# Heads product of a pre-norm attention block in array tiles of 64 rows by 32 columns, with its waits placed ahead of the product before it

### Which function is being tuned?

```python
def attn(x):                      # x is already layer-normed
    q = x @ Wq + bq                               # 512 -> 16 heads x 32
    kv = (x @ Wdown + bdown) @ Wup + bup          # 512 -> 128 -> 16 x (32 + 32)
    k, v = split(kv)
    att = softmax(einsum('bthd,btgd->bthg', q, k) / sqrt(32))   # 16 x 16 for each token
    return einsum('bthg,btgd->bthd', att, v).reshape(B, T, D) @ Wout + bout

def ffn(x):                       # x is already layer-normed
    s = x @ Win + bin_                            # 512 -> 64
    h = relu(s[..., None] * W1 + b1)              # 64 x 16
    g = einsum('btmh,mh->btm', h, W2) + b2        # 64
    return g @ Wout2 + bout2                      # 64 -> 512

x = x + attn(layernorm(x))
x = x + ffn(layernorm(x))
```

### What does the change do?

The heads product contracts 64 rows instead of 128: `p_diag` has two diagonal places instead of four, and each token group's lower and upper 64 rows are two matmuls that write to different banks (bank 6 for the lower, 7 for the upper) instead of one. There are 128 matmuls of 64 moving columns for each block instead of 64 of 128. A bank now holds both token tiles of one half, so VectorE waits for both before it transposes either. The waits of the heads product and of the next scores are issued ahead of the last matmul of the feed-forward output product (where there is one); the semaphore increment at the start of the scores, which nobody waited for, is gone.

```diff
@@ -130,7 +130,7 @@
         p_sum = sb("p_sum", [P, TILES, QUAD * R])
         p_rsum = sb("p_rsum", [P, TILES, QUAD * R])
         pT = sb("pT", [P, 2, TILES, QUAD, PAIRS, H])
-        p_diag = sb("p_diag", [P, C, 2, TILES, QUAD, PAIRS, H])
+        p_diag = sb("p_diag", [P, ROW_TILES, 2, TILES, QUAD, PAIRS, H])
         o_tok = sb("o_tok", [P, TILES, H, DH])
         oT = [sb(f"oT_{n}", [P, KC, TOK], F32R) for n in ("hi", "lo")]
         x1 = sb("x1", [P, TILES, D])
@@ -203,7 +203,6 @@
         v_done = sem("v_done")
         v_turned = sem("v_turned")
         v_ready = sem("v_ready")
-        scores_begun = sem("scores_begun")
         s_done = sem("s_done")
         s_maxed = sem("s_maxed")
         s_centered = sem("s_centered")
@@ -309,7 +308,7 @@
                     for c in range(C):
                         for odd in range(2):
                             rows = slice(32 * c + H * odd, 32 * c + H * odd + H)
-                            sp.dma_start(p_diag[rows, c, odd].rearrange("p t q r h -> p (t q r h)"),
+                            sp.dma_start(p_diag[rows, c % ROW_TILES, odd].rearrange("p t q r h -> p (t q r h)"),
                                          pT[rows, odd].rearrange("p t q r h -> p (t q r h)")).then_inc(pdiag_in, 16)
 
                 if live(s):
@@ -735,10 +734,10 @@
 
             def turn_outputs(b):
 
-                for t in range(TILES):
-                    wait_half(o_done, b, t)
-                    nc.vector.transpose(o_tok[:, t], ps[:, BANK_O + t, :].rearrange("p (j h) -> p h j", h=H)
-                                        ).then_inc(o_turned, 1)
+                wait_block(dve, o_done, ROW_TILES, b)
+                for t in range(TILES):
+                    nc.vector.transpose(o_tok[:, t], ps[:, BANK_O:BANK_O + 2, TOK * t:TOK * t + TOK].rearrange(
+                        "p a (j h) -> p h a j", h=H)).then_inc(o_turned, 1)
 
             def latent_lo(b):
 
@@ -886,12 +885,14 @@
                 wait_bank(pe, (k_turned, TILES, b - 1))
                 transposes(xn, BANK_XT, xT_done)
 
-            def scores(b):
+            def scores_waits(b):
 
                 wait_block(pe, q_ready, 1, b)
                 wait_block(pe, kdiag_in, 16 * QUAD, b)
                 wait_bank(pe, *((x1_ready, TILES, b - 2), (q_turned, TILES, b))[isinstance(b, int) and b < 2:])
-                pe.sem_inc(scores_begun, 1)
+
+            def scores(b):
+
                 for t in range(TILES):
                     for pair in range(PAIRS):
                         for c in range(C):
@@ -993,27 +994,40 @@
                                                 start=(n + c == 0), stop=(n == 2 and c == KC - 1))
                 last.then_inc(y_done, 1)
 
-            def head_outputs(b):
+            def head_outputs_waits(b):
 
                 wait_block(pe, vrows_turned, TILES, b)
                 wait_bank(pe, (v_turned, TILES, b + 1), (o_turned, TILES, b - 1))
                 wait_block(pe, pdiag_in, 16 * R, b)
+
+            def head_outputs(b):
+
                 for t in range(TILES):
                     for pair in range(PAIRS):
                         for quad in range(QUAD):
-                            rows = slice(DH * quad, DH * quad + DH)
-                            last = nc.tensor.matmul(
-                                ps[rows, BANK_O + t, :].rearrange("p (c r o h) -> p c r o h", c=C, o=2, h=H)[:, :, pair],
-                                v_rows[:, t, quad, pair, :], p_diag[:, :, :, t, quad, pair, :], start=True, stop=True)
-                    last.then_inc(o_done, 1)
-
-            def ffn_output(b, *bank_users):
+                            out = slice(DH * quad, DH * quad + DH)
+                            for half in range(ROW_TILES):
+                                rows = slice(HALF * half, HALF * half + HALF)
+                                last = nc.tensor.matmul(
+                                    ps[out, BANK_O + half, :].rearrange("p (t c r o h) -> p t c r o h", t=TILES, c=2, o=2, h=H)[
+                                        :, t, :, pair],
+                                    v_rows[rows, t, quad, pair, :], p_diag[rows, :, :, t, quad, pair, :],
+                                    start=True, stop=True)
+                                if (t, pair, quad) == (TILES - 1, PAIRS - 1, QUAD - 1):
+                                    last.then_inc(o_done, 1)
+
+            def ffn_output(b, s, *bank_users):
 
                 weights(b, W_2)
                 wait_block(pe, g_split, TILES, b)
                 wait_bank(pe, *bank_users)
                 for t in range(TILES):
                     for w in (HI, LO):
+                        if (t, w) == (TILES - 1, LO):
+                            if live(s - 1):
+                                head_outputs_waits(s - 1)
+                            if live(s):
+                                scores_waits(s)
                         last = nc.tensor.matmul(ps[:, BANK_OT + t, :], g_parts[:, t, :], w2o[w][:, :],
                                                 start=(w == HI), stop=(w == LO))
                     last.then_inc(f2_done, 1)
@@ -1026,6 +1040,7 @@
                 q_product(0, 0)
                 q_product(0, 1)
                 xT_transposes(1)
+                scores_waits(0)
 
             def step(s, par):
                 if live(s - 1):
@@ -1053,9 +1068,13 @@
                 if live(s + 1):
                     xT_transposes(s + 1)
                 if live(s - 3):
-                    ffn_output(s - 3, (oT_split, 2, s - 2))
+                    ffn_output(s - 3, s, (oT_split, 2, s - 2))
+                elif live(s - 1):
+                    head_outputs_waits(s - 1)
                 if live(s - 1):
                     head_outputs(s - 1)
+                if live(s) and not live(s - 3):
+                    scores_waits(s)
 
             def tail(e, f):
 
@@ -1067,9 +1086,9 @@
                 x2T_transposes(f, f % 2, (x2T_split, 2, e))
                 hidden_sums(e, (x2T_split, 2, f))
                 ffn_input(f, (s_ready, 1, e))
-                ffn_output(e, (x2T_split, 2, f))
+                ffn_output(e, STEPS, (x2T_split, 2, f))
                 hidden_sums(f, (out_summed, TILES, e))
-                ffn_output(f, (out_summed, TILES, e))
+                ffn_output(f, STEPS, (out_summed, TILES, e))
 
             pe.wait_ge(consts_set, 7)
             xT_transposes(0)
```

### What does the profiler show before the change?

How to read it: one execution, slowest core, us unless ns; L and a number is a source line. 1 busy time by engine, 2 the same in 40 slices (tenths; PEclk the granted TensorE clock), 3 DMA queues, 4 the chain that set the end, 5 groups by cost and what they waited for, 6 DMA issues and landing times.

```text
span 907.0 us, 26620 instructions
## 1 busy us (share of the span) xinstructions
PE 853.2 (94%) x10752; PEld 718.9 (79%) x10752; DVE 758.4 (84%) x1165; ACT 530.7 (59%) x1096; POOL 541.2 (60%) x527
## 2 busy tenths in 40 slices
PE   4888999999999999999999999999999999999755
PEld 3667888788888888888888888888888888888644
DVE  4696888888888899888888988888899888888732
ACT  5634656476565656656565576565656756554443
POOL 3576655557665666666556757665566666566330
PEclk9998999999999999999999999999999999999976
DMA  8332323233322332333133233322332333222201
GB/s 249 101 83 77 102 58 88 82 98 102 104 63 76 104 95 86 97 104 86 53 104 104 81 96 100 104 63 76 104 98 84 96 104 92 55 75 76 66 24 47
DMA packets 36116, 80.65 MB, mean 89 GB/s; under 512 B 13424, under 2 KB 13936, under 8 KB 36080
## 3 DMA queue, kind: packets, MB, share of 16 engines
q1 hardware_dynamic: 36080, 80.13, 29.6%
HBM read 38.16 MB, written 16.78 MB: 61 GB/s over the span
## 4 chain that ended last, share of the span: by engine, by line
PE 90%; DVE 5%; ACT 2%; issue 1%; POOL 1%; DMA 0%; ACTq 0%; POOLq 0%
PE ps L992 21%; PE ps L932 19%; PE ps L879 10%; PE ps L976 9%; PE ps L957 7%; PE ps L1005 6%; PE ps L915 6%; PE ps L901 5%; PE ps L943 5%; PE ps L1017 3%; ACT h_ffn L553 0%; DMA x_tok<-in_L_attn_x_dram 0%; ACT xn L515 0%; DVE k_col L693 0%; ACT x_unread L530 0%
## 5 line engine op out<-in xcount | busy, mean ns | idle before, releaser
L400 POOL TENSOR_TENSOR k_col<-k_col,bk_col 128x1024 f32<-128x1024 f32 x32 | 77.3, 2415 | 116.7 <-DVE k_col L693 116.7
L553 ACT ACTIVATE h_ffn<-s_ffn,b_col,w_col 128x256 f32<-128x256 f32 x256 | 129.7, 589 | 2.9
L595 ACT ACTIVATE g_parts<-ps,b_col 64x128 fp32r<-64x128 f32 x64 | 23.3, 364 | 158.8 <-PE ps L957 158.0
L434 POOL TENSOR_TENSOR prob<-prob,p_rsum 128x512 f32<-128x512 f32 x64 | 66.8, 1065 | 73.7 <-DVE p_rsum L757 73.7
L515 ACT ACTIVATE out_tok<-x,shift,rstd 128x512 f32<-128x512 f32 x64 | 48.7, 808 | 67.6 <-POOL shift L394 67.6
L782 DVE TENSOR_TENSOR x<-ps,x_res 128x512 f32<-128x512 f32 x64 | 44.2, 691 | 41.2 <-PE ps L992 40.3
L400 POOL TENSOR_TENSOR v_col<-v_col,bv_col 128x1024 f32<-128x1024 f32 x32 | 77.4, 2420 | 0.0
L452 POOL TENSOR_TENSOR x1b<-x,bo_row 128x1024 f32<-128x1024 f32 x32 | 76.9, 2403 | 0.0
L444 POOL TENSOR_TENSOR x_res<-x_res,bo_row 128x1024 f32<-128x1024 f32 x32 | 76.6, 2394 | 0.0
L932 PE MATMUL ps<-wq_hi,xT_hi 128*128 128x512 f32 x256 | 76.2, 420 | 0.0
L400 POOL TENSOR_TENSOR q_col<-q_col,bq_col 128x1024 f32<-128x1024 f32 x32 | 76.1, 2378 | 0.1
(11 more groups left out here) (116 smaller groups left out, 2258.4 us busy)
## 6 DMA issues: line engine op xcount, KB each, us to landing
x_tok<-in_L_attn_x_dram SPq DMA_DIRECT2D x32, 512.0 KB, 4.0
k_diag<-k_col SPq DMA_DIRECT2D x128, 128.0 KB, 2.4
x_res<-in_L_attn_x_dram SPq DMA_DIRECT2D x32, 512.0 KB, 4.9
out_dram<-out_tok SPq DMA_DIRECT2D x32, 512.0 KB, 3.0
p_diag<-pT SPq DMA_DIRECT2D x256, 32.0 KB, 2.0
h_ffn<-in_L_attn_Wq_dram SPq DMA_DIRECT2D x1, 1024.0 KB, 8.7
stage<-in_L_attn_Wout_dram SPq DMA_DIRECT2D x1, 1024.0 KB, 6.6
x1b<-in_L_attn_Wup_dram SPq DMA_DIRECT2D x1, 512.0 KB, 6.0
```

The costliest lines, as they stand in the source:

```text
L400: nc.gpsimd.tensor_tensor(v, v, bias_col[:, :].unsqueeze(1).to_broadcast([P, TILES * 32, H]), ALU.add).then_inc(ready, 1)
L434: nc.gpsimd.tensor_tensor(prob[:, t], prob[:, t], p_rsum[:, t, :].unsqueeze(2).to_broadcast([P, QUAD * R, H]), ALU.mult).then_inc(p_ready, 1)
L553: last = nc.scalar.activation(h_ffn[:, n, :], s_ffn[:, :], ACT.Relu, bias=b1_col[:, n:n + 1], scale=w1_col[:, n:n + 1])
```

### What were the times without the change?

| | |
|---|---|
| time, median of 3 runs | 905.99 us (904.69 to 906.92) |
| profiled execution | 908.86 us, its span 907.0 us |
| granted TensorE clock, mean | 0.976 of full speed |
| busy: PE, DVE, ACT, POOL | 94%, 84%, 59%, 60% of the span |
| chain that ended last | PE 90%, DVE 5%, ACT 2%, issue 1%, POOL 1% |
| scores (L901) | 4096 matmuls of 64 x 32 tiles, moving 64 columns, 48.4 us busy |
| heads product (L1005) | 2048 matmuls of 128 x 32 tiles, moving 128 columns, 64.1 us busy |

### What happened to the run time?

The edit cost 0.87% of the run time.

The changed kernel took 914.24 us (median of 6 runs, 911.77 to 916.38), the kernel before, beside it, 906.71 us: a ratio of 1.0087, 95% interval 1.0064 to 1.0109. It is slower by 7.5 us; 900 us with a gain had been forecast. The two profiled executions lie nearer to each other than the medians: 912.68 us, 1.6 us under the median, for the changed kernel and 908.86 us, 2.2 us over it, for the kernel before.

The account below looks back on a forecast made before the run. A loop over several engines, about 26.05 us a block, was taken to bound the kernel; of 0.65 us saved on TensorE 0.18 would come through, 32 x 0.18 = 6 us, so 906 - 6 = 900 us, range 889 to 905.

Parts of the forecast that it names:

- Which engine sets the pace in the steady state: Loop from x2T transposes through hidden sums to the end of out_tok, not TensorE alone: 25.96 us, about 26.05 with hand-over.
- What TensorE would save, 0.65 us a block: Between last feed-forward output product and x2T transposes: 0.43 us from faster small products, some 0.2 to 0.3 from hidden waits.
- How much comes through, 0.18 us a block: Of 0.65 us saved a block, 0.1 to 0.25 shorten it; the rest becomes a wait ahead of the x2T transposes.
- The slack: Time from ScalarE's end of out_tok to the x2T transposes that read it: 0.06 and 0.28 us.
- 32 x 0.18 = 6 us: Gain of 0.18 us a block taken over all 32 blocks: 906 - 6 = 900 us.
- The strongest way to the other side: Outputs turn after both banks, x1 needed one product earlier: VectorE's loop 0.15 us a block longer, 911 us; slower 0.07.
- the hand-over: Passage from the end of out_tok to the next x2T transposes, lifting the loop from 25.96 to about 26.05 us.

### Why was the prediction wrong?

**Main cause.** The narrow heads product doubles the small instructions of that product (64 records a block to 128), so that with the scores 256 small products, each with a weight load, stand in a row and are used up in 3 us. Where this code runs for the first time (steps 1 to 5 and 30 to 32, which are written out, and the loop's first pass, steps 6 and 7), the instructions do not arrive that fast, and TensorE stands still for 1 to 2 us in nearly every such step: 16.6 us of issue waits in the changed kernel, 9.7 us in the kernel before, 3.5 us with the waits moved and the old tiles (in one profiled run of each). The loop's own instructions ran through from the second pass on. Where the scores break off at the same place of step 5, with 39 products to go, the wait was 1.79 us behind the narrow heads product and 0.51 us behind the old one. What shows it: with the tiles alone the kernel took 915.07 us and with the waits alone 904.52 us; with the narrow product only in step 5 and the loop, 25 of 32 blocks, it took 904.17 us, with it only in the other 7 blocks 909.76 us; and with four more steps written out ahead of the loop the changed kernel took 922.60 us instead of 914.24. That the delay is the fetch of code is read from this and from the packets of the instruction queue (31 to 44 with those four steps); the fetch of one block was not followed by itself, and whether it has to wait for the kernel's own transfers was not tested.

By the Trainium skill, "Runtime: NRT & Kernel Launch", section "Instruction fetch mechanics", the engine's own queue fetches the next block while the current one runs, and its cost is mostly hidden. In the trace of the changed kernel this holds for the slow products, which show no such waits, and not for runs of products of 10 ns each: in or right behind them 1.0 to 2.1 us stay visible each time.

Point by point:

- **Which engine sets the pace in the steady state: right.** The forecast was that not TensorE but a loop over several engines sets the pace, from the x2T transposes over the hidden sums and the second layer norm back to them, about 26.05 us. Measured: 26.06 us a looped step in the changed kernel, 26.07 us with the waits alone, 26.08 us with the tiles alone. Every changed version runs into the same floor, and in the changed kernel TensorE waits up to 0.24 us for the layer norm ahead of the x2T transposes of looped steps.
- **What TensorE would save, 0.65 us a block: right in kind, at the high end.** From the start of the heads product to that of the scores 2.08 us became 1.66 us at the loop's turn, and 1.89 us became 1.20 us inside it: 0.42 to 0.69 us.
- **How much comes through, 0.18 us a block: too high.** It was 26.14 - 26.06 = 0.08 us at most: with four more steps written out ahead of it, the old kernel's loop, unchanged, took 26.09 us a step. The slack had been read from two steps (0.06 and 0.28 us), and the gain was set near the middle of its range where the mean step of before, over 22 steps, was nearer to the floor. That is 1.8 us or less in the loop instead of 4 us.
- **"32 x 0.18 = 6 us": the step that failed.** It took all 32 blocks as passes of the loop. Ten of the steps are written out or a first pass, and there TensorE's code is what counts, not its busy time. The two traces differ there by stalls of a kind that the trace of before already had: issue waits of 3.08, 2.03, 1.43, 0.92 and 0.92 us, all in or right behind the small products and none of this length in the later passes of the loop. I left them out of the sum, and with them that the change would put 64 more products in front of each.
- **The strongest way to the other side: wrong in its mechanism.** It had the outputs' transposes behind both banks and the earlier wait for x1 stretch the loop by 0.15 us a block, to 911 us. No looped step became longer: 26.06 us. The time came near 911 us for another reason.

A stall can cost more than its own length where the clock follows. In the changed kernel with four more steps written out, the step with stalls of 1.12 and 1.99 us took 30.4 us for 26.07, 4.4 us more for 3.1 us of stalls, and the granted clock was 0.70 in the 5 us behind the second. At the kernel's end this is not shown: the clock fell there with and without a stall.

### What carries over to other kernels?

Splitting a product into twice as many small ones changes two things: the array time, which the steady state shows, and the number of instructions, which showed here only where code runs for the first time. Before counting a gain for all blocks, look at the issue waits of the first and the last steps apart from the loop's, and count how many small products follow each other there: here 128 matmul records of the heads product and 128 of the scores in 3 us were too many. The split can be kept in the loop alone; here that took the loss away (904.17 us), but gained nothing clear over moving the waits alone (904.52 us).

In a loop that closes over several engines, sum the part that the change does not touch: here 16.51 us from the start of the x2T transposes to the end of the hidden sums and 9.45 us from there to the end of the second layer norm. It bounds the gain: with 0.09 us for the hand-over it gave 26.05 us, and 26.06 to 26.08 us were measured.

### What did the runs show of the hardware?

- TensorE's stalls in new code moved by a nearly steady distance: 22 to 27 products earlier in each step of 400 matmul records, and about 40 products later in one of 336 (in the kernel before with 40 to go at 134.01 us, ahead of the first product behind the scores at 162.68 us).
- A loop of two steps, some 1,600 instructions of TensorE, ran without such a stall from its second pass on, with 26.06 us a step. The issue waits at the jump back were 0.15 to 0.19 us in the changed kernel, and 0.48 to 0.53 us with the narrow product and the waits left at their old places.
- The length of a stall alone does not decide whether the granted clock falls. After the stalls of 1.65 to 1.89 us in steps 4 to 7 of the changed kernel it stayed at 1.00, and with four more steps written out also after two of 2.12 us. After stalls of 1.99, 2.36 and 3.08 us in other places it was 0.70, 0.66 and 0.50 in the 5 us stretch that followed, and after one of 1.79 us in step 3 of the kernel with the narrow product in step 5 and the loop alone it was 0.66. Behind the stall of 3.08 us the next products took nearly twice their time (the first four q products 2.05 us for 1.18).
